# One attention and FFN kernel: y applied a step later, its scale and shift in two homes, zero weights for the missing hidden units

## What was changed

`y` of a batch moves one step later, and within ScalarE's step from the end to the place between `k_parts` and exponential 1. `rstd2` and `shift2` get two homes, so that GpSimd may write those of the next pair while ScalarE still reads the last; the maxima of |y| follow three steps behind where they were, and the loop makes three more (mostly empty) steps. The third chunk's missing 32 rows of the quantised weights `gu_q` are cleared once by GpSimd in step 22, and gate, up, SiLU and their product then cover 128 rows instead of 96; the eight clearings of `h` are gone.

```diff
-        shift2 = sb("shift2", [P, 2], F32)
-        rstd2 = sb("rstd2", [P, 2], F32)
+        shift2 = sb("shift2", [P, 2, 2], F32)
+        rstd2 = sb("rstd2", [P, 2, 2], F32)
...
-        LEAD, LAG = 3, 4
-        FILL = 8
+        LEAD, LAG = 3, 7
...
@@ GpSimd, step
-                if FILL <= b < FILL + NBLK:
+                if is_batch(j, p, WEIGHTS + 10):
+                    pool.wait_ge(gu_prep, 5)
                     pool.wait_ge(q_lo, min(a + 1, NB))
-                    pool.memset(h[CH[-1]:P, b - FILL, NCH - 1, :], 0.0).then_inc(h_filled, 1)
-                    pool.wait_ge(h_filled, b - FILL + 1)
+                    pool.memset(gu_q[CH[-1]:P, :, NCH - 1, :], 0.0).then_inc(pad_cleared, 1)
+                    pool.wait_ge(pad_cleared, 1)
...
+                    wait(pool, rstd2_done, 2 * jc)
...
-                    wait(pool, y_done, 2 * jc)
-                    pool.tensor_tensor(rstd2[:, :], ve2[:, :], minus_half[:, :], ALU.pow).then_inc(rstd2_done, 1)
+                    wait(pool, y_done, 2 * (jc - 1))
+                    pool.tensor_tensor(rstd2[:, jc % 2, :], ve2[:, :], minus_half[:, :], ALU.pow).then_inc(rstd2_done, 1)
...
@@ ScalarE, step: after k_parts, ahead of exponential(1)
+                je, pe_ = later(j, p, -5)
+                e = number(je, pe_)
+                if exists(je, pe_, NB):
+
+                    act.wait_ge(rstd2_done, 2 * je + 2)
+                    act.activation(y[:, e, :], x1[:, e, :], ACT.Identity, scale=rstd2[:, je % 2, pe_:pe_ + 1],
+                                   bias=shift2[:, je % 2, pe_:pe_ + 1]).then_inc(y_done, 1)
                 exponential(1)
...
                 exponential(3)
-                je, pe_ = later(j, p, -4)
-                e = number(je, pe_)
-                if exists(je, pe_, NB):
-
-                    act.wait_ge(rstd2_done, 2 * je + 2)
-                    act.activation(y[:, e, :], x1[:, e, :], ACT.Identity, scale=rstd2[:, pe_:pe_ + 1],
-                                   bias=shift2[:, pe_:pe_ + 1]).then_inc(y_done, 1)
...
@@ ScalarE, hidden
-                        act.activation(silu[0:CH[c], p, c, :], gate_ps[c][0:CH[c], :], ACT.Silu,
-                                       scale=gu_deq[0:CH[c], 0, c:c + 1]).then_inc(silu_done, 1)
+                        act.activation(silu[:, p, c, :], gate_ps[c], ACT.Silu,
+                                       scale=gu_deq[:, 0, c:c + 1]).then_inc(silu_done, 1)
...
@@ TensorE
                 pe.wait_ge(gu_prep, 5)
+                pe.wait_ge(pad_cleared, 1)
...
-                        pe.matmul(gate_ps[c][0:CH[c], :], gu_wT[:, 0, c, 0:CH[c]], xqT[:, p, :],
+                        pe.matmul(gate_ps[c], gu_wT[:, 0, c, :], xqT[:, p, :],
...
@@ VectorE, step
-                    if je > 0:
-                        largest(je - 1)
+                jy, py = later(j, p, -7)
+                if py == 0 and exists(jy, py, NB):
+                    largest(jy)
...
-                if is_batch(je, pe_, NB - 1):
-                    largest(je)
...
-                    dve.wait_ge(h_filled, NBLK)
...
-                        dve.scalar_tensor_tensor(out=h[0:CH[c], n, c, :], in0=up_ps[c][0:CH[c], :],
-                                                 scalar=gu_deq[0:CH[c], 1, c:c + 1], in1=silu[0:CH[c], p, c, :],
+                        dve.scalar_tensor_tensor(out=h[:, n, c, :], in0=up_ps[c],
+                                                 scalar=gu_deq[:, 1, c:c + 1], in1=silu[:, p, c, :],
```

More of the change, by code:

```diff
@@ L173, in xattn_ffn_kernel @@
         w_filled = sem("w_filled")
-        h_filled = sem("h_filled")
+        pad_cleared = sem("pad_cleared")
         zeroed = sem("zeroed")
@@ L413, in step @@
                     pool.wait_ge(var2, 2 * jc + 2)
-                    wait(pool, y_done, 2 * jc)
-                    pool.tensor_tensor(rstd2[:, :], ve2[:, :], minus_half[:, :], ALU.pow).then_inc(rstd2_done, 1)
+                    wait(pool, y_done, 2 * (jc - 1))
+                    pool.tensor_tensor(rstd2[:, jc % 2, :], ve2[:, :], minus_half[:, :], ALU.pow).then_inc(rstd2_done, 1)
                     pool.wait_ge(rstd2_done, 2 * jc + 1)
-                    pool.tensor_tensor(shift2[:, :], neg_mean2[:, :], rstd2[:, :], ALU.mult).then_inc(rstd2_done, 1)
+                    pool.tensor_tensor(shift2[:, jc % 2, :], neg_mean2[:, :], rstd2[:, jc % 2, :], ALU.mult).then_inc(rstd2_done, 1)
                 if exists(j, p, NB):
@@ L726, in gate_up @@
                             wait(pe, h_dve, (NCH - 1) * (n - 1) + c)
-                        pe.matmul(up_ps[c][0:CH[c], :], gu_wT[:, 1, c, 0:CH[c]], xqT[:, p, :],
+                        pe.matmul(up_ps[c], gu_wT[:, 1, c, :], xqT[:, p, :],
                                   start=True, stop=True).then_inc(upped, 1)
```

## The program it belongs to

```python
# 32 batches of 128 tokens, width 128, 16 heads of 8; FFN width 352
x = x + _L0_xattn_ref(_layernorm(x, axis=-1), ctx_1024, ctx_1024)      # softmax attention
x = x + _L0_ffn_ref(_layernorm(x, axis=-1), clip_x, clip_down, w_gate, w_up, w_down)

# _L0_ffn_ref
def _act_fake_quant(x, clip_factor):
    scale = jax.nn.sigmoid(clip_factor) * jnp.max(jnp.abs(x)) / QMAX   # maximum over the whole tensor
    return jnp.clip(_ste_round(x / scale), -QMAX - 1.0, QMAX) * scale
xq = _act_fake_quant(x, clip_x[0])
gate = jnp.einsum('bsh,ih->bsi', xq, _weight_fake_quant(w_gate))
up = jnp.einsum('bsh,ih->bsi', xq, _weight_fake_quant(w_up))
h = _act_fake_quant(jax.nn.silu(gate) * up, clip_down[0])
return jnp.einsum('bsi,hi->bsh', h, _weight_fake_quant(w_down))
```

## Where the time went without the edit

| what | number |
|---|---|
| median of three runs | 208.68 us |
| the profiled execution, its time and its span | 207.71 us, 205.9 us |
| PE, DVE, ACT, POOL busy, of the span | 85%, 82%, 73%, 67% |
| y activations on ACT (L527), 32 of them | 15.9 us busy, 21.0 us idle before them, all of it until `shift` of POOL (L417), 15 times |
| `o_sb` turned on PE (L668) | 14.0 us busy, 7.8 us idle before it, until `o_sb` of ACT |
| mean granted TensorE clock, of full speed | 0.967 |

### Its profile

How to read it: one execution, slowest core, us unless ns; L and a number is a source line. 1 busy time by engine, 2 the same in 40 slices (tenths; PEclk the granted TensorE clock), 3 DMA queues, 4 the chain that set the end, 5 groups by cost and what they waited for, 6 DMA issues and landing times.

```text
span 205.9 us, 7539 instructions
## 1 busy us (share of the span) xinstructions
PE 174.3 (85%) x2886; PEld 117.0 (57%) x2886; DVE 168.8 (82%) x348; ACT 149.6 (73%) x311; POOL 138.2 (67%) x300
## 2 busy tenths in 40 slices
PE   4999999998979879899999999999978767485750
PEld 1357776675657647676676677767744232134640
DVE  3388898988958997999999999879442999996893
ACT  3338779787575959688797797787867999817930
POOL 7856598787877797797897877645421676501782
PEclk9999999999979999999999999999999999998596
DMA  4455576495853445344754434410000000000355
GB/s 140 89 127 118 117 115 121 83 131 90 120 130 66 92 81 104 89 94 109 80 107 102 88 71 56 79 31 2 3 0 0 3 0 0 0 0 3 97 159 153
DMA packets 48979, 15.71 MB, mean 76 GB/s; under 512 B 35824, under 2 KB 48944, under 8 KB 48944
## 3 DMA queue, kind: packets, MB, share of 16 engines
q1 hardware_dynamic: 48944, 15.23, 37.5%
HBM read 4.74 MB, written 2.10 MB: 33 GB/s over the span
## 4 chain that ended last, share of the span: by engine, by line
PE 38%; issue 17%; ACT 17%; POOL 16%; DVE 7%; SPq 2%; DMA 1%; ACTq 0%; POOLq 0%; DVEq 0%
PE psum L632 8%; PE psum L660 8%; PE psum L623 8%; PE psum L679 7%; ACT ctx_sb L554 4%; POOL rstd L415 4%; PE psum L668 3%; POOL q_parts L396 3%; ACT q_parts L516 2%; DVE hq L942 2%; ACT o_sb L494 2%; ACT probs L486 2%; ACT hi L577 2%; POOL h L403 1%; DVE h L918 1%
## 5 line engine op out<-in xcount | busy, mean ns | idle before, releaser
L832 DVE TENSOR_REDUCE neg_max<-psum 128x4 bf16<-128x512 f32 x128 | 87.0, 685 | 15.5 <-PE psum L632 15.1
L486 ACT ACTIVATE probs<-psum 128x512 f32<-128x512 f32 x128 | 74.6, 596 | 8.8 <-PE psum L637 7.5
L623 PE MATMUL psum<-ident_b,neg_max 128*128 128x128 bf16 x512 | 50.8, 222 | 0.0
L637 PE MATMUL psum<-q_stack,k_stack 32*128 32x128 f16 x512 | 50.4, 217 | 0.0
L632 PE MATMUL psum<-k_stack,q_stack 32*128 32x128 f16 x512 | 50.4, 217 | 0.0
L623 PEld LDWEIGHTS psum<-ident_b,neg_max 128*128 128x128 bf16 x512 | 32.1, 98 | 14.1 <-issue 6.1
L632 PEld LDWEIGHTS psum<-k_stack,q_stack 32*128 32x128 f16 x512 | 28.4, 93 | 14.4 <-issue 1.5
L660 PE MATMUL psum<-probs,v_pad 128*32 128x128 f32 x1024 | 35.5, 280 | 0.0
L390 POOL TENSOR_TENSOR k_parts<-ctx_sb,k_parts 128x256 f16<-128x256 f32 x32 | 21.4, 668 | 14.7 <-ACT k_parts L508 14.6
L527 ACT ACTIVATE y<-x,shift,rstd 128x128 f32<-128x128 f32 x32 | 15.9, 500 | 21.0 <-POOL shift L417 21.0
L637 PEld LDWEIGHTS psum<-q_stack,k_stack 32*128 32x128 f16 x512 | 28.4, 93 | 0.3
(11 more groups left out here) (85 smaller groups left out, 255.0 us busy)
## 6 DMA issues: line engine op xcount, KB each, us to landing
x_sb<-in_x_dram SPq DMA_DIRECT2D x16, 128.0 KB, 2.4
ctx_sb<-in_ctx_dram SPq DMA_DIRECT2D x16, 128.0 KB, 2.5
out_dram<-x SPq DMA_DIRECT2D x8, 256.0 KB, 2.3
k_stack<-k_parts SPq DMA_TRANSPOSE x32, 2.6
q_stack<-q_parts SPq DMA_TRANSPOSE x32, 2.7
w_dn<-in_L_ffn_w_down_dram SPq DMA_DIRECT2D x1, 176.0 KB, 4.4
w_gu<-in_L_ffn_w_gate_dram SPq DMA_DIRECT2D x1, 128.0 KB, 3.1
w_gu<-in_L_ffn_w_up_dram SPq DMA_DIRECT2D x1, 128.0 KB, 3.6
```

The source lines that it names most:

```text
L486: act.activation(probs[:, pb, (g + 1) % NG, :], col_scores[cb % 3], ACT.Exp, scale=SCALE).then_inc(exped, 1)
L623: pe.matmul(bank[:, t * S:(t + 1) * S], neg_max[:, gs, t:t + 1].to_broadcast([P, P]), ident_b[:, :], start=(t == 0), stop=False, skip_grou ...
L637: return pe.matmul(bank[:, t * S:(t + 1) * S], k_stack[rows_of, number(js, ps) % STACKS, t, :], q_stack[rows_of, number(js, ps) % STACKS, ...
L832: dve.tensor_reduce(neg_max[:, g, :], row_scores[(NG * b + g) % 3].rearrange("q (t k) -> q t k", t=NT), AX.X, ALU.max, negate=True).then_i ...
```

## Forecast, written ahead of the run

With the loop through the engines cut, TensorE bounds a pair, VectorE close behind. Steady pairs 2.2 us, clearing pairs 5.1 and first pairs 0.8 sum to 8.1 us won: 200.6 us, range 198.5 to 204.0.

## On the chip

Change in run time: -3.1%.

The changed kernel takes 201.38 us (200.99 to 202.25, four runs) beside 208.59 us for the kernel before (four runs). The ratio is 0.9685, with a 95% interval of 0.9641 to 0.9729: 7.2 us faster. Measured once more on another occasion its ratio was 0.959 (0.9497 to 0.9683). Ratios leave slow runs out: here one run of the move of `y` alone, which took 324.76 us with matmuls of 321 ns mean in place of 222 at a recorded clock of 1.00, and the 202.34 us run of the changed kernel's second measurement.

A forecast was written before the change was run, and what follows sets the result against it.

The forecast's parts named there:

- The reading of ScalarE's order: ScalarE's step: y waits 1.12 us for the shift, o_sb stands behind it; one step later o_sb follows the exponentials at once.
- TensorE as the new bound: Steady pairs: TensorE already busy 7.88 of 8.15 us, so only about 0.27 us a pair, 2.2 us over eight pairs.
- wait of 0.45 us for `o_sb`: Pairs before the change: TensorE waits 0.45 us for o_sb, which stands behind y on ScalarE.
- VectorE close behind: Pairs of batches with the loop cut: TensorE bounds a pair, with VectorE the next closest bound; no size given.
- The first pairs: First pairs of batches: they wait in the same way as the others, and give some 0.8 us.
- The pairs with clearings: Four pairs where GpSimd also clears h: fall from 9.28 to about 8.0 us each, 5.1 us won.
- The clearings' own cost: GpSimd's clearings of h: each costs 0.52 us, and one in each pair lies in the loop, ahead of the scale.
- Work in the middle of ScalarE's step: y's 0.49 us in mid-step: expected to be absorbed, as ScalarE is busy for 6.75 of 8.15 us.
- The strongest way to a slower kernel: y between exponentials delays TensorE 0.49 us in 32 steps: 15.7 us lost, 216.3 us; slower by over 0.5%: chance 0.03.
- The FFN: FFN after the batches: hardly changes, as 128 rows instead of 96 on the same 512 columns take the same time.

## Afterwards

### Why the prediction was right, and where one term was off

The kernel was forecast at 200.6 us and to be 8.1 us faster; it measured 201.38 us, 7.2 us faster (ratio 0.9685), and 0.959 in a second measurement.

**Main cause.** Before, every steady pair of batches went once around a loop through three engines: GpSimd's split of q, scale and shift; then ScalarE's `y`, which waited about 1.1 us for the shift, and the `o_sb` copy behind it; then TensorE's turn of `o_sb` and its scores, on which ScalarE's next exponentials and the next split of q depend. With `y` one step later the shift is nearly always there. ScalarE's idle time ahead of `y` fell from 21.0 to 1.5 us, TensorE's ahead of the turn from 7.8 us to none, and a steady pair from 8.15 to 7.82 us. With the move of `y` alone, and the clearings of `h` still in, the kernel took 199.8 us, 0.9553 of the time before, as fast as the whole change or faster; with the zero weights alone and `y` where it was it took 204.3 us, 0.9807, and kept 17.9 us of waits for the shift.

**The reading of ScalarE's order was right.** That `o_sb` was late because it stood behind a waiting `y` is what the trace showed. The Trainium skill, page "PSUM — Partial Sum Buffer", section "Engine vs sequencer instructions", says that the queues of ScalarE, VectorE and GpSimd are strictly first in, first out; the trace agrees, as the `o_sb` copy began only at 93.53 us, behind a `y` that ended its wait at 93.13, although the batch's product was complete a microsecond earlier.

**TensorE as the new bound, right.** The forecast said that TensorE, busy for 7.88 of 8.15 us in a steady pair, leaves only some 0.27 us a pair to win, 2.2 us in the later pairs. The trace after has TensorE busy for the whole of 7.85 us, and from batch 14 to 31 it won 2.1 us. Not every pair reaches that: from batch 10 to 18 the pairs take 8.1 to 8.7 us, which was not followed up. The share of PE in the chain that ended last rose from 38% to 55%, GpSimd's fell from 16% to 1%. The forecast's wait of 0.45 us for `o_sb` was that of the weight load; the matmuls sat idle for 0.27 us, which is just what a pair had to give. "VectorE close behind" shows too: its share rose from 7% to 22%.

**The first pairs, right.** 0.8 us were forecast for the pairs ahead of the clearings; from batch 2 to 6 it was 0.7 us.

**The pairs with clearings: right mechanism, term mis-sized.** The four pairs of batches in which GpSimd also cleared part of `h` were put at 5.1 us, on the assumption that they would fall from 9.28 to about 8.0 us each. In the profiled execution from batch 6 to 14 only 2.7 us were won. The assumption left out the clock: of the 37.10 us that the forecast started from TensorE was busy for 32.89, 8.2 us a pair, since it ran for 2.90 us at half the granted clock there. By the forecast's own bound, TensorE's busy time, the change had 4.2 us to win in these pairs, and 5.1 only if the clock also stayed up. It did not in the execution after, which has a long step of 6.26 us instead of 3.90: TensorE waited about 1 us for a DMA transpose of `k_stack`, and a little later ran for 2.93 us at half the clock. The excess of this step is 2.4 us, as much as is missing. The second trace of the changed kernel has such a step too, of 7.05 us. With `y` a step later but at the end of ScalarE's step no step was as long, the clock stayed up, and the same stretch won 4.9 us; 3.7 us of that is TensorE's idle time, which fell from 4.7 to 1.1 us, and some 1.2 us its busy time, which was shorter as the clock did not fall. So the loop itself was worth less than the sum said, and a wait outside the sum took part of it back.

**The clearings' own cost, right in kind.** The forecast counted a clearing only as it lay in the loop. With `y` moved and the eight clearings still there, the steps from batch 9 to 15 took 25.45 us against 24.84 without them, and the next seven took 0.84 us less, so 0.52 us of GpSimd's time each, eight times, cost nothing in the end.

**Work in the middle of ScalarE's step, right within about 1%.** The strongest way to a slower kernel was that `y` between the exponentials would delay TensorE by 0.49 us in each of 32 steps. ScalarE waited for TensorE ahead of its exponentials for 12.0 us after, 7.5 before: it had the slack. With `y` at the end of the step instead the kernel took 199.4 us (0.9568, against 0.9685 and 0.959 in the middle). So the middle is no gain and may cost about 1%; the traces put the difference into the one long step, and whether the place of `y` brings that on is not shown.

**The second home did nothing here.** With one home again the kernel took 200.7 us (0.9644), and GpSimd waited once for `y`, 0.7 us. The Trainium skill, page "Perfetto Trace Analysis", section "Optimization Strategy", says that the same gap repeating on the engine that should be saturated can mean that there are too few buffers for the next tile. The gap here did repeat, ahead of 13 turns of `o_sb`, but one home and two measured the same with `y` moved, and in the kernel before GpSimd never waited for `y`, so never for the one home to come free: it was the order on ScalarE, not a missing buffer.

**The FFN.** 128 rows instead of 96 were forecast to take the same time. From the last `o_sb` copy to the end it is 56.51 us after and 57.21 before. The difference is not the row count: the repeated changed kernel, with 128 rows, took 57.29 us there, and the move alone, with 96, took 56.43.

### What to carry to other kernels

When an engine waits for an operand and the next instruction in its queue is what another engine wants, move the waiting one by a whole step before anything else: the step mattered 3 to 4% here, a second buffer nothing that was measured, and the place within the step at most about 1%. Price such a move by what the next engine has left, here the 0.27 us by which TensorE fell short of being busy for a whole pair, and not by the 1.12 us of the wait. Look at the clock of the stretch first: time that the engine spends at a lower clock counts as busy, and the move does not remove it. Work that lies in a loop looks expensive until the loop is cut: the clearings won 3.9 us when taken out alone and nothing that could be measured on top of the move.

### What the runs showed of the hardware

After a wait TensorE's clock fell late. In the execution after, TensorE had 0.63 us of work in 1.67 us, then ran 1.60 us at a granted clock of 1.00, and only then fell to 0.50, the lower level of 1.2 GHz, for 2.93 us, although it was busy all the time. The kernel before has the same pattern once, behind a wait for `o_sb` (windows of the kernel before):

```profile
55.00:57.65 2.65, 1.23 (x25) 0.74 (x23) 2.46 (x5) 0.82 (x3) 2.32 (x8) 1.00 1.06 78
57.65:59.30 1.65, 1.65 (x30) 1.21 (x34) 0.63 (x2) 1.65 (x5) 0.83 (x3) 0.95 0.54 110
59.30:62.20 2.90, 2.90 (x46) 2.02 (x46) 1.11 (x4) 1.61 (x4) 2.59 (x7) 0.50 0.55 141
```

The second trace of the changed kernel has it too: 0.29 us of work in 1.90 us, 1.40 us at 1.00, then 3.70 us at a mean of 0.54. The move alone and the kernel with one home also had a wait of 1.0 and 1.2 us, near batch 6, and there the clock stayed at full level through all batches, as it did with `y` at the end. So each trace has one fall within the batches or none. In the execution after and in the kernel before a fall cost about 1.4 us, half of 2.9 us (an estimate).

TensorE also met its transposes. Before, it never waited for `k_stack`; after, it did once, although the slowest landing was much the same (4.4 us before, 4.6 after). That the shorter steps are the reason is likely but not shown. Why the transposes near batches 7 to 9 land late was not tried. The nearest thing in time are the loads of the weights, which share the queue, but that is only where they stand.
